# Cross attention: the three-part split of the row maxima on Pool in place of DVE

### What is the reference?

```python
Q = (q @ w_q.T).reshape(B, S, N_HEAD, D_K).transpose(0, 2, 1, 3)
K = (k @ w_k.T).reshape(B, S, N_HEAD, D_K).transpose(0, 2, 1, 3)
V = (v @ w_v.T).reshape(B, S, N_HEAD, D_K).transpose(0, 2, 1, 3)
scores = jnp.einsum('bhqd,bhkd->bhqk', Q, K) / jnp.sqrt(jnp.float32(D_K))
scores = jnp.where(mask == 0, jnp.float32(NEG_INF), scores)
attn = jax.nn.softmax(scores, axis=-1)
x = jnp.einsum('bhqk,bhkd->bhqd', attn, V)
```

### What does the change do?

`split_maxima` moves from DVE's program to Pool's. Pool's first cast is an addition of a zero. On DVE it stood at the head of each step, ahead of that step's maxima; on Pool it stands ahead of `place_values(3)` and the copy of the bias for step 0, behind both `cross_parts` for step 1, behind `place_values(0)` and `cross_deviations` for step 2, and between `place_values(1)` and `place_values(2)` for step 3.

```diff
+            def split_maxima(s, g):
+                pool.wait_ge(m_done, at(s, 16, FREE + 16))
+                m = mx[:, :, 4 * g:4 * g + 4]
+                p3 = mxp[:, :, 0:12].rearrange("p t (j h) -> p t j h", j=3)
+                free = zero[:].rearrange("p (a b) -> p a b", a=1).broadcast_to([P, NB, 4])
+                link(nc.gpsimd.tensor_tensor(p3[:, :, 0], m, free, ALU.add))
+                link(nc.gpsimd.tensor_tensor(mxr[:], m, p3[:, :, 0], ALU.subtract))
+                link(nc.gpsimd.tensor_copy(p3[:, :, 1], mxr[:]))
+                nc.gpsimd.tensor_tensor(p3[:, :, 2], mxr[:], p3[:, :, 1], ALU.subtract).then_inc(mx_ready, 1)
...
             def cross_sequence(b, jobs, one, two):       # Pool
                 new_turn()
+                split_maxima(4 * b + 1, 1)
                 pool.wait_ge(xpv_done, at(b, 16, FREE))
                 place_values(3)
...
                     cross_parts(KC + 1, b + 1, jobs.of["k", 1])
                     cross_parts(1, b + 1, jobs.of["q", 1])
+                split_maxima(4 * b + 2, 2)
+                if one:
                     pool.wait_ge(xjob_read, jobs.of["v", 1] + 2)
                     pool.wait_ge(xpv_done, at(b, 16, FREE + 4))
                     place_values(0)
                 if two:
                     cross_deviations(b + 2)
+                split_maxima(4 * b + 3, 3)
                 if one:
                     pool.wait_ge(xpv_done, at(b, 16, FREE + 8))
                     place_values(1)
+                    split_maxima(4 * b + 4, 0)
                     pool.wait_ge(xpv_done, at(b, 16, FREE + 12))
                     place_values(2)
...
             cross_parts(0, 1, CROSS_AHEAD.index(("q", 0, 1)))
+            split_maxima(0, 0)
             cross_sequence(0, cross_first(), True, True)
...
-            def split_maxima(s, g):                      # DVE
-                dve.wait_ge(m_done, at(s, 16, FREE + 16))
-                m = mx[:, :, 4 * g:4 * g + 4]
-                p3 = mxp[:, :, 0:12].rearrange("p t (j h) -> p t j h", j=3)
-                link(vec.tensor_copy(p3[:, :, 0], m))
-                link(vec.tensor_tensor(mxr[:], m, p3[:, :, 0], ALU.subtract))
-                link(vec.tensor_copy(p3[:, :, 1], mxr[:]))
-                vec.tensor_tensor(p3[:, :, 2], mxr[:], p3[:, :, 1], ALU.subtract).then_inc(mx_ready, 1)
...
                 for t in range(UNITS):                   # DVE
                     g, kb = t // NB, t % NB
                     s, maxima = 4 * b + g, one or g < 2
-                    if kb == 0 and (one or g < 3):
-                        split_maxima(s + 1, (g + 1) % 4)
                     if maxima:
                         max_tile(s + 2, (g + 2) % 4, 4 * kb)
...
             for s in range(2):
                 for i in range(16):
                     max_tile(s, s, i)
-                if s == 0:
-                    split_maxima(0, 0)
```

### What did one profiled run look like?

One profiled execution on the slowest core, in us unless ns is written; L12 is line 12 of the kernel. 1 busy time (PEld: TensorE's weight loads), 2 busy tenths in 40 slices (PEclk: granted clock), 3 DMA queues, 4 the chain that ended last, 5 costly groups with the idle time before them and its releaser, 6 DMA issues.

```text
span 1933.7 us, 23848 instructions
## 1 busy us (share of the span) xinstructions
PE 1639.7 (85%) x6816; PEld 694.9 (36%) x6816; DVE 1085.4 (56%) x2117; ACT 935.1 (48%) x1211; POOL 402.4 (21%) x643
## 2 busy tenths in 40 slices
PE   3288999999999999955888988888898688899999
PEld 1022232323232322321233333333343245557666
DVE  3166776667676767644877777777777100131220
ACT  1177777677777676700455554555555400022221
POOL 2203122222222121026342514425320000000000
PEclk9598999999999999966889989999999889989999
DMA  3303030303030302013423333233221066400000
GB/s 135 71 1 71 1 72 1 72 0 71 0 72 0 71 15 57 1 56 108 122 69 101 95 95 90 78 98 90 75 84 36 20 144 161 110 11 11 22 22 22
DMA packets 91351, 117.39 MB, mean 61 GB/s; under 512 B 8417, under 2 KB 82722, under 8 KB 89986
## 3 DMA queue, kind: packets, MB, share of 16 engines
q1 hardware_dynamic: 86146, 105.92, 20.3%
q10 hardware_dynamic: 5120, 10.49, 2.2%
HBM read 82.43 MB, written 33.95 MB: 60 GB/s over the span
## 4 chain that ended last, share of the span: by engine, by line
PE 66%; DVE 8%; DMA 7%; issue 6%; POOL 4%; ACT 4%; SPq 4%; DVEq 0%; ACTq 0%; POOLq 0%
PE psum L532 10%; PE psum L632 6%; PE psum L773 6%; PE psum L782 6%; PE psum L658 6%; PE psum L644 5%; PE psum L522 3%; PE psum L498 3%; PE psum L622 3%; PE psum L545 3%; PE psum L513 3%; DMA heads<-scr_k 2%; PE psum L609 2%; DMA sq<-in_b 2%; DVE mx L1344 2%
## 5 line engine op out<-in xcount | busy, mean ns | idle before, releaser
L1245 DVE SCALAR_TENSOR_TENSOR SS<-psum,cs,G 128x512 f32<-128x512 f32 x512 | 358.6, 746 | 250.8 <-PE psum L545 174.8
L1344 DVE TENSOR_REDUCE mx<-psum 128x1 f32<-128x512 f32 x512 | 334.4, 687 | 112.7 <-PE psum L632 108.9
L904 ACT ACTIVATE PP<-psum 128x1024 f32<-128x1024 f32 x256 | 259.6, 1020 | 216.2 <-PE psum L644 199.6
L826 ACT ACTIVATE PP<-SS 128x1024 f32<-128x1024 f32 x256 | 270.3, 1056 | 80.0 <-DVE SS L1245 78.0
L532 PE MATMUL psum<-PP,v 128*64 128x512 f32 x1024 | 289.6, 646 | 2.5 <-ACT PP L826 0.8
L632 PE MATMUL psum<-heads 96*128 96x512 bf16 x512 | 194.8, 414 | 56.7 <-DVE mx L1344 53.3
L820 ACT ACTIVATE G<-psum,cs 128x512 f32<-128x512 f32 x256 | 175.0, 683 | 124.9 <-PE psum L522 115.5
L522 PE MATMUL psum<-heads 128*128 128x512 f16 x256 | 104.2, 407 | 83.6 <-DMA heads<-scr_k 41.7
L644 PE MATMUL psum<-heads 99*128 99x512 bf16 x508 | 160.3, 399 | 13.1 <-issue 11.4
L658 PE MATMUL psum<-PP,vx 128*32 128x512 f32 x1024 | 142.8, 631 | 5.2 <-ACT PP L904 5.2
L632 PEld LDWEIGHTS psum<-heads 96*128 96x128 bf16 x512 | 51.0, 100 | 242.9 <-DVE mx L1344 194.2
(11 more groups left out here) (189 smaller groups left out, 2084.8 us busy)
## 6 DMA issues: line engine op xcount, KB each, us to landing
scr_xk<-part SPq DMA_DIRECT2D x96, 128.0 KB
heads<-scr_xk SPq DMA_DIRECT2D x32, 384.0 KB, 4.1
heads<-scr_q SPq DMA_DIRECT2D x32, 256.0 KB, 6.1
heads<-scr_k SPq DMA_DIRECT2D x32, 256.0 KB, 6.8
v<-in_mask SPq DMA_DIRECT2D x8, 1024.0 KB, 4.9
scr_k<-part SPq DMA_DIRECT2D x48, 128.0 KB
scr_xq<-part SPq DMA_DIRECT2D x48, 128.0 KB
heads<-scr_xq SPq DMA_DIRECT2D x32, 192.0 KB, 2.9
```

What stands on the lines that cost most here:

```text
L826: nc.scalar.activation(PP[:, kb // 2, 2 * (kb % 2):2 * (kb % 2) + 2], SS[:, kb % 2], ACT.Exp).then_inc(exp_done, 1)
L904: nc.scalar.activation(PP[:, kb % 2, 2 * p:2 * p + 2], psum[:, 2 * p:2 * p + 2], ACT.Exp, scale=float(XD) ** -0.5).then_inc(xexp_done, 1)
L1245: vec.scalar_tensor_tensor(SS[:, kb % 2, half], PAIR[kb % 2][half][:], cs[:, half, h:h + 1], G[:, kb % 2], ALU.mult, (ALU.add, ALU.subtrac ...
L1344: vec.tensor_reduce(mx[:, i % NB, 4 * g + i // NB:4 * g + i // NB + 1], MAXB[i % 2], AX.X, ALU.max, negate=True).then_inc(m_done, 1)
```

### How long did it take before?

| what | us |
|---|---|
| median of 3 runs | 1937.49 (1935.47 to 1938.78) |
| the profiled execution's own time | 1935.46 |
| its span in the trace | 1933.7 |
| TensorE (PE) busy over the span | 1639.7 (85%) |
| DVE busy | 1085.4 (56%) |
| Pool busy | 402.4 (21%) |
| from 1200 to 1300 us, cross attention: PE / DVE / Pool busy | 86.70 / 76.75 / 33.23 |
| DVE split, L1352 to L1355, 32 of each, busy | 14.9 + 8.7 + 25.7 + 5.6 |
| mean of one: L1352, L1353, L1354, L1355 | 0.465, 0.272, 0.802, 0.175 |
| PE idle ahead of the scores for the maxima (L632), whole span | 56.7, of it 53.3 put down to DVE's maxima |
| one of those waits, before the L632 at 1216.94 | 2.46 |

### What was predicted before the run?

In-order TensorE was taken to bound the cross-attention stage, stopping for score banks unread by DVE or inserted jobs not ready. Turn, second and third place: -45 + 38 + 19 = +12 us, predicting 1949 us, range 1928 to 1966.

### What happened to the run time?

New time over old: 1.018, so slower.

| | median us | runs |
|---|---|---|
| before | 1938.13 | 4, 1935.47 to 1942.34 |
| with the change | 1973.69 | 4, 1968.48 to 1977.67 |

The ratio is 1.018, 95% interval 1.0149 to 1.0211: 35.6 us slower, above the range on record. The profiled execution took 1972.09 us, its span is 1970.3 us.

What follows compares the result with a forecast made beforehand.

Steps and rivals of the forecast that it cites:

- The turn of the batch: Where one batch passes to the next: Pool splits ahead of its bias copy; seven turns at 6.4 us give back 45 us.
- Second place: Split behind Pool's parts of q: transposes wait 4.3 us, about 1 us more for the clock; seven batches, 38 us lost.
- Third place: Split behind the deviations, 4.0 us late, partly replacing a 2.46 us DVE wait: about 3.2 us in six batches, 19 us lost.
- The fourth place: Last of the four splits in a batch, moved to Pool: claimed to cost nothing.

### Why the direction was right and the size wrong

The forecast was slower by 12 us, 1949 us; the kernel became slower by 35.6 us (1938.1 to 1973.7).

**Main cause of the outcome.** At the second of the four places in a batch, Pool's program puts the split behind the splitting of k and q into parts. TensorE reaches the transposes of the maxima and idles 4.0 to 4.1 us in six batches and 3.15 us in one, 27.6 us in all, and then runs at 1.2 GHz for a while. With this one split back on DVE the kernel took 1936.6 us, 37 us less than the changed kernel and no different from the kernel before. With all splits on Pool and the second and third only moved ahead of Pool's long work, it took 1915.5 us. So the loss is where the split stands in Pool's order; that Pool executes it costs nothing that shows. The cross-attention stage, from the first transposes of the maxima to the first matmul behind it, took 610.8 us so, and 611.7 us with those two splits on DVE.

**The turn of the batch, forecast at -45 us: the step that failed.** The forecast took the loss at one turn, 4.18 us idle and 2.2 us of slow clock, times seven. With the turn's and the fourth split on Pool and the other two on DVE, the stage fell by 20.7 us only: 15.7 us of idle time and 4.9 us of busy time. The price of one turn was about right, the count was wrong. TensorE had waited for DVE at four turns only, 4.17, 4.18, 4.13 and 4.43 us, together 16.9 us. There the stretch across the turn, from the fourth-place transposes to the second-place ones of the next batch, got shorter by 6.8 to 7.1 us each time, 27.7 us in all. At the other three turns it stood 3.61, 3.81 and 3.78 us for another reason that the change doesn't touch, which covered DVE's delay (an operation of 3.52 us at two of them, of 2.51 us at the last). And 7.0 us of the 27.7 were lost again elsewhere, 6.5 of them up to the end of the second batch; 5.8 of the 7.0 are busy time. The list of TensorE's waits before the change had the count: 53.3 us on DVE's maxima can't hold seven turns of 4.18 us beside six waits of about 3.08 us behind DVE's count of the mask and six of about 2.46 us behind the normalisation, which make 62.5 us.

**Second place, forecast at +38 us: right in mechanism, somewhat small.** The forecast worked out the wait at 4.3 us a batch; 4.08 us was measured. It gave the clock about 1 us a batch, 8 us in all. With only this split late the stage was 43.7 us longer than with neither the second nor the third late, 26.7 us of it idle and 17.0 us busy. The 1.2 GHz did not end with the stop: 10.6 us of the busy time lie between the late transposes and those of the third place, and 6.1 us between those and the fourth. In the fourth to sixth batch the granted clock in these stretches was 0.79 to 0.93 with the late split and 1.00 without. TensorE was at the lower level there even behind pauses that had not lowered it without the late split: behind a pause of 2.49 us in the fourth batch one matmul took 0.61 us with it and 0.39 us without.

**Third place, forecast at +19 us: right in mechanism and near in size.** The wait of 4.0 us came as forecast (3.97 us), and it replaced the later wait of 2.46 us on DVE. With this split alone late the stage was 16.5 us longer, 6.0 us of it idle and 10.5 us busy, where the forecast had about 12 and 7; with it back on DVE beside a late second one, the stage was 12.6 us shorter (667.98 to 655.36).

**The fourth place, forecast to cost nothing: right.** In the changed kernel TensorE waits ahead of the transposes at the second and third places, and not at the fourth.

**The sum.** The turn alone, 24 us short of its forecast, accounts for the miss of 23.6 us. The 5.7 us too little at the second place, the 2.5 us too much at the third, and the 3.8 us by which both late splits together cost less than one by one cancel, which is luck.

On the clock, the Trainium skill, page "TensorE: Matmul & The Clock Gate", section "HAM oscillation — how this bites in real kernels", says that a pause, if it is long enough, that recurs between bursts of matmuls makes the clock fall again each time, so that the cost is paid at every pause. The trace agrees for the late second split: with it late and the third not, the granted clock between its transposes and the next was 0.78 to 0.93 in all seven batches. Pauses of about 3.08 us on DVE were followed by a matmul of 0.61 us in place of 0.39 us in four of six batches of the changed kernel and in two of six before the change. What one stop costs in clock is therefore an average over batches, not a price for each.

Left open: why TensorE idles some 3.7 us at three of the turns, in all kernels. The trace of the kernel before shows two packets of instructions arriving in each of these stretches and none at the other four turns, so a wait for instructions is likely, but not shown. Open too is why the first two batches took more busy time with the turn's split on Pool.

### What carries over to other kernels?

Work that moves to an in-order engine gets the place that its new program gives it: for each place, set the end of the work ahead of it against the moment when the consumer arrives, and put a short operation that others wait for ahead of long ones that nobody waits for yet. Here the same operations cost 36 us in one order and saved 25 us in another. And before a gain read at one spot is multiplied by the number of rounds, go through the rounds: the total in the list of waits is an upper bound for the idle time that can be saved.

### What did the runs show of the hardware?

- A cast of 128x16 elements on DVE took 3.52 us beside a Pool copy of 128x2048 and ended with it; alone it took 0.17 us. The four operations of the split took 0.20 to 0.23 us each on Pool in the better order (up to 0.29 us in the changed kernel), against 0.17 to 0.18 us on DVE when undisturbed.
- A Pool subtraction of 128x512 took 2.01 us beside DVE's pass over the mask (128x2048) and 1.15 or 1.16 us without it.
- The same matmuls were busy 541.2 us in the stage before the change, 560.8 us with it and 535.3 us in the better order, at granted clocks of 0.92, 0.89 and 0.93: the late second split by itself cost 26.7 us of idle time and 17.0 us of busy time.
